# A selective-scan phase: decays ahead of the other activations, and the norms' small operations on ScalarE

## The chip, the cores and the metric

The kernel runs on one core of a Trainium2 chip. Its time is device microseconds of one execution; 3507.34 us is the median of three (3504.86 to 3509.22) before the change. Engines are named TensorE (PE in the rows, PEld for its weight loads), VectorE (DVE), ScalarE (ACT), GpSimd (POOL) and SyncE (SP, which issues most DMAs). SBUF is the working memory, PSUM the accumulator memory.

## The reference, cut to what matters

The program is a small language model over 32 sequences of 256 tokens with width 192: token mixing, attention and MLP, then a Mamba block beside a graph convolution, then a mixture of experts. The change touches the Mamba part alone:

```python
xn = layernorm(x)                                   # the first norm
x_gcn = xn @ gcn_w + gcn_b + conv7(xn)
xm, z = split(xn @ m_in_w); xm = silu(conv4(xm))
dt, B, C = split(xm @ m_xproj_w); dt = softplus(dt @ m_dt_w + m_dt_b)
dA  = exp(dt[..., None] * A)                        # the decays
dBx = dt[..., None] * B * xm[..., None]
h_t = dA_t * h_{t-1} + dBx_t                        # the scan, 16 states a channel
y = (sum_n h * C + m_D * xm) * silu(z)
mo = y @ m_out_w
g = sigmoid(x_gcn @ gate_gcn_w + mo @ gate_mamba_w + biases)
out = layernorm((g * x_gcn + (1 - g) * mo) @ out_w + out_b + xn)   # the second norm
```

## The kernel before, in words

The 8192 tokens are cut into 16 blocks of 512 (two sequences). In the scan phase each block is 24 steps: 384 channels times 16 states are 24 groups of 2 x 128 rows, and a step scans one group over both sequences, a tile of 128 x 1024. All engines run written-out loops over blocks and steps (`body_pe`, `body_act`, `body_dve`, `body_gp`, `body_sp`), each engine takes its instructions strictly in the order written, and semaphores alone tie them together. A body works on three blocks at once: the scan of block i, the front of block i+1 (norm, projections, convolution, softplus) and the back of block i-1 (gate, output projection, second norm).

A step k goes so. GpSimd multiplies u = dt * xm by B (dBx, `dbx_step`, L778) into one of six buffers `hb`, three steps ahead. ScalarE writes exp(dt * A) into a pair of PSUM banks (`decay`, L1464), two steps ahead; the banks 0 to 1 and 2 to 3 alternate, so decay k waits until step k-2 has been used, and zeroes the first column of each sequence anew (`reset`, L1443) where the scan has written over it. VectorE scans (`scan_dve`, L1879): decay from PSUM, dBx from `hb`. Then h is multiplied by C: on VectorE (L1885) at 18 steps, where the scan's result lies in PSUM, and on GpSimd (`hc_gp_step`, L783) at the six steps of `ON_POOL`, where the scan writes into `hb`. TensorE sums over the states (`state_sum`, L1260) and with that frees the buffer of `hb`; after eight steps VectorE adds the skip term (`y_dve`, L1870).

In `body_act` the decay of step k+2 stands at the end of step k, behind everything else that ScalarE does in that step. Step 11 holds silu of xm, tanh of the gate (two halves, behind `gate_pe` of TensorE), silu of z and the halving of the gate; steps 14 and 15 hold softplus as abs, exp and ln. ScalarE's functions come in tables; a load (ACT_TABLE_LOAD) stands where the next function needs another one.

The norms go over three engines. VectorE takes mean and variance (bn_stats, bn_aggr), adds eps (L1797, L1798 for the first norm, L1860 for the second), GpSimd raises to the power -1/2 (`rs_c_step`, L746, and `root_o`, L753), VectorE forms -mean * rstd (`nb_dve`, L1804, and `nbo_dve`, L1864), and ScalarE applies both (`xn_act`, L1478, and `onorm_act`, L1561).

## Time and profile before

| | |
|---|---|
| median of three executions | 3507.34 us |
| the profiled execution, and its span from first to last instruction | 3513.94 us, 3512.1 us |
| busy in the span: TensorE, VectorE, ScalarE, GpSimd | 2845.4 (81%), 2009.4 (57%), 1398.5 (40%), 1997.7 (57%) us |
| busy from 800 to 2600 us (scan phase): the same | 1422.56, 1527.66, 913.60, 1436.15 us of 1800 |
| instructions that the profile shows for the phase | 384 scans (16 blocks of 24), 288 products on VectorE, 96 on GpSimd |

An engine's busy time is the union of its instructions; register, branch and semaphore instructions and the issue of DMAs are not counted. An instruction that stands waiting inside the engine counts as busy. Idle time is put down to the instruction whose semaphore came last.

### The profile page before, as it was taken

The page shows a single profiled execution, that of the slowest core. Times are in us where ns is not written, and L with a number is a line of the kernel's source. Part 1 is how long each engine was busy: PE and PEld are TensorE (multiplying, and loading weights), DVE is VectorE, ACT ScalarE, POOL GpSimd, SP SyncE. Part 2 cuts the span into 40 slices and gives each one's busy share as a digit, 9 for nine tenths or more (in the row PEclk, how much of TensorE's full clock was granted, in tenths as well). Part 3 has the DMA queues.
Part 4 walks back from the last instruction along what each step waited for, and adds up shares of the span by engine and source line. Part 5 has one row for each costly group of instructions (what it writes and reads, how often), then busy time and mean ns, then how long its engine had stood idle before and what let it go on. Part 6 is the DMA issues. An engine that isn't in the chain of part 4 may idle for free. (4 is left out here: it accounts for less than half of the span.)

```text
span 3512.1 us, 45024 instructions
## 1 busy us (share of the span) xinstructions
PE 2845.4 (81%) x12060; PEld 1612.5 (46%) x12061; DVE 2009.4 (57%) x3188; ACT 1398.5 (40%) x2445; POOL 1997.7 (57%) x1133
## 2 busy tenths in 40 slices
PE   4679999847877887787878787878766669999998
PEld 3557777611222221222212221222125669999998
DVE  2212332249789878888898888888847721111111
ACT  1212222235555555455545454455423323333332
POOL 5401111137788877887779777877857733333333
PEclk8869999958888888888888888888875589999999
DMA  4300000023213321223213221222213367776675
GB/s 118 94 14 14 13 13 13 10 78 111 94 49 102 102 92 62 98 90 102 84 66 102 93 99 48 98 95 81 76 50 109 103 159 162 162 162 163 163 164 117
DMA packets 182580, 318.20 MB, mean 91 GB/s; under 512 B 29828, under 2 KB 84765, under 8 KB 182278
## 3 DMA queue, kind: packets, MB, share of 16 engines
q1 hardware_dynamic: 153734, 285.28, 26.8%
q0 software_dynamic: 28800, 32.40, 5.0%
q8 instruction: 18, 0.29, 0.0%
q14 instruction: 28, 0.23, 0.0%
HBM read 245.60 MB, written 59.48 MB: 87 GB/s over the span
## 5 line engine op out<-in xcount | busy, mean ns | idle before, releaser
L778 POOL TENSOR_TENSOR arena<-arena 128x1024 f32<-128x1024 f32 x336 | 787.0, 2355 | 150.5 <-PE ps L1260 150.5
L1879 DVE TENSOR_TENSOR_SCAN ps<-ps,arena 128x1024 f32<-128x1024 f32 x288 | 658.5, 2286 | 222.7 <-ACT ps L1464 210.7
L1260 PE MATMUL ps<-arena,fold 128*32 128x512 f32 x1536 | 465.3, 693 | 343.6 <-DVE arena L1870 194.2
L1464 ACT ACTIVATE ps<-arena,nega 128x510 f32<-128x510 f32 x768 | 492.0, 673 | 24.6 <-DVE arena L1879 17.3
L708 POOL DMA_INDIRECT out_dram<-arena x136 | 212.0, 1559 | 466.2 <-DMA out_dram<-arena 233.0
L1205 PE MATMUL ps<-arena,wconv 128*96 128x512 f32 (+1 forms) x704 | 413.7, 706 | 2.1 <-DVE arena L1820 2.1
L959 PE MATMUL ps<-arena 96*128 96x128 f32 x3264 | 388.2, 276 | 0.0
L959 PEld LDWEIGHTS ps<-arena 96*128 96x128 f32 x3264 | 384.0, 193 | 0.0
L1260 PEld LDWEIGHTS ps<-arena,fold 128*32 128x32 f32 x1536 | 61.8, 115 | 676.2 <-issue 403.8
L1885 DVE TENSOR_TENSOR arena<-ps,arena 128x1024 f32<-128x1024 f32 x288 | 352.6, 1224 | 11.0
L1405 ACT ACTIVATE arena<-ps 128x768 f32<-128x768 f32 x136 | 110.2, 810 | 453.9 <-PE ps L959 453.9
L975 PE MATMUL ps<-arena 128*128 x1632 | 287.5, 326 | 0.0
L783 POOL TENSOR_TENSOR arena<-arena 128x1024 f32<-128x1024 f32 x96 | 225.5, 2349 | 97.5 <-DVE arena L1879 97.4
L1443 ACT ACTIVATE ps<-arena 128x4 f32<-128x4 f32 x289 | 49.7, 172 | 567.6 <-DVE arena L1885 567.0
L975 PEld LDWEIGHTS ps<-arena 128*128 128x128 f32 x1632 | 261.8, 190 | 0.0
L1205 PEld LDWEIGHTS ps<-arena,wconv 128*96 128x96 f32 (+1 forms) x704 | 112.9, 186 | 307.3 <-issue 293.9
L729 POOL TENSOR_TENSOR arena<-arena,exps_half 128x4 f32<-128x4 f32 x32 | 32.4, 1011 | 386.2 <-DVE arena L1747 386.2
L1927 DVE TENSOR_SCALAR arena<-ps,arena 128x192 f32<-128x192 f32 x136 | 56.8, 418 | 335.0 <-PE ps L975 335.0
L1879 DVE TENSOR_TENSOR_SCAN arena<-ps,arena 128x1024 f32<-128x1024 f32 x96 | 218.9, 2280 | 0.0
L1763 DVE TENSOR_TENSOR arena<-arena,ps 128x768 f32<-128x768 f32 x16 | 15.3, 955 | 278.2 <-PE ps L1089 278.2
L1111 PE MATMUL ps<-arena 96*128 96x512 f32 x384 | 170.0, 592 | 1.1 <-ACT arena L1423 1.1
L1918 DVE COPY arena<-arena 128x1 f32<-128x1 f32 x136 | 20.4, 150 | 255.8 <-DMA out_dram<-arena 241.4
(250 smaller groups left out, 4436.7 us busy)
## 6 DMA issues: line engine op xcount, KB each, us to landing
arena<-w_dram SPq DMA_DIRECT2D x136, 576.0 KB, 4.6
arena<-dt_scratch SPq DMA_DIRECT2D x192, 256.0 KB, 3.0
arena<-u_scratch SPq DMA_DIRECT2D x192, 256.0 KB, 3.5
arena<-bc_scratch SPq DMA_DIRECT2D x120, 256.0 KB, 3.7
arena<-slots_scratch SPq DMA_DIRECT2D x136, 97.0 KB, 3.3
dt_scratch<-arena SPq DMA_DIRECT2D x48, 256.0 KB, 3.6
...
```

The lines of the kernel that those rows point to most:

```text
L708: gp.indirect_dma_start(out=out, out_offset=bass.IndirectOffsetOnAxis(ap=tok_s[j], axis=0), in_=ys[j], in_offset=None, compute_op=ALU.add) ...
L778: nc.gpsimd.tensor_tensor(hb[k % HRING], ub[q % 2], Bb[j][m].unsqueeze(1).broadcast_to([P, 2, BT]), ALU.mult)\
L783: nc.gpsimd.tensor_tensor(hb[k % HRING], hb[k % HRING], Cb[j][k % GROUPS].unsqueeze(1).broadcast_to([P, 2, BT]), ALU.mult)\
L959: last = nc.tensor.matmul(ps[:, 2 * j + f // 3, (f % 3) * P:(f % 3 + 1) * P], w, xT[j][:, k, :], start=(k == 0), stop=(k == KT - 1))
L975: ins = nc.tensor.matmul(ps[:, 5 + h, 0:D], hTs[h][:, f, :], w, start=(f == 0), stop=(f == FT - 1))
L1111: last = nc.tensor.matmul(ps[:, 6 + f % 2, :], w0[:, k, f * P:(f + 1) * P], x2T[:, k, :], start=(k == 0), stop=(k == KT - 1))
L1205: last = nc.tensor.matmul(ps[0:KP, 7, :], wconv[0:rows, r, m * KP:(m + 1) * KP], xnT[j][0:rows, k, :, tap:tap + SEQ], start=(r == 0), stop ...
L1260: last = nc.tensor.matmul(ps[r:r + 32, 4, :], fold[:, :], hb[k % HRING][:, s, :], start=(m == 0), stop=(m == GROUPS - 1))
L1405: nc.scalar.activation(hTs[j].rearrange("p (a b) t -> p a (b t)", b=3), ps[:, 2 * j:2 * j + 2, 0:3 * P], ACT.Silu).then_inc(e_silu.sem, 1)
L1464: last = nc.scalar.activation(ps[:, b + s, :].rearrange("p (s t) -> p s t", s=SPB)[:, :, 1:SEQ], dtb[q % 2][:, s, :].rearrange("p (s t) -> ...
L1879: V.tensor_tensor_scan(out=buf if k in ON_POOL else da, data0=da, data1=buf, initial=0.0, op0=ALU.mult, op1=ALU.add).then_inc(scan.sem, 1)
L1885: V.tensor_tensor(hb[k % HRING], ps[:, b:b + 2, :], Cb[j][m].unsqueeze(1).broadcast_to([P, 2, BT]), ALU.mult).then_inc(hc.sem, 1)
```

## The change

Four things are moved. (1) Six other steps have their product on GpSimd, and four of these, 5, 8, 13 and 16 (`SPARE`), take their decay in a third buffer: two rows of `up_`, in SBUF, which later hold u of the next block. The other 20 steps alternate over the PSUM banks as before, so a decay waits for the last step with the same home (`decay_before`). (2) In `body_act` the decays now stand at the head of a step, and a decay of `SPARE` one step earlier still. Exp and Ln share one table, loaded by name at two places. (3) The eps and -mean * rstd operations of both norms go to ScalarE (`var_c_act`, `nb_c_act`, and `var_o_act`, `nb_o_act` of the same kind). (4) On VectorE y stands right behind the scan of steps 8, 16 and 0, ahead of product and convolution; TensorE issues all in_proj of the next block in step 8, z in steps 2, 5 and 6, and the rest of gcn in step 0; GpSimd has fuse in step 14, the second norm's power in 19, behind the gating of y, and the tails in 22 and 23.

```diff
-ON_POOL = (3, 7, 11, 15, 19, 23)
+ON_POOL = (1, 5, 8, 13, 16, 20)
+SPARE = (5, 8, 13, 16)
...
+def decay_home(k):
+    return 4 if k in SPARE else 2 * (sum(n not in SPARE for n in range(k)) % 2)
+def decay_before(k):
+    n = (k - 1) % STEPS
+    while decay_home(n) != decay_home(k):
+        n = (n - 1) % STEPS
+    return n
...
+        spare = up_[:, 0:2, :]
...
+                gp.wait_ge(scan.sem, scan.at(i - 1, SPARE[-1] + 1))
...
-                if back and k == 12:
+                if back and k == 14:
                     fuse_gp(gp, i - 1)
                 if front and k == 18:
                     u_gp(gp, i + 1, 1 - j, 2)
                 if k == 19:
                     yz_gp(gp, i, j, 0)
-                if back and k == 18:
+                if back and k == 19:
                     root_o(gp, i - 1)
-                if back and k >= 21:
-                    tail_gp(gp, i - 1, k - 21)
+                if back and k == 22:
+                    tail_gp(gp, i - 1, 0)
+                if back and k == 23:
+                    tail_gp(gp, i - 1, 1)
+                    tail_gp(gp, i - 1, 2)
...
-                if k in (2, 4, 5):
-                    in_proj(pe, i, j, (2, 4, 5).index(k), z=True)
+                if k in (2, 5, 6):
+                    in_proj(pe, i, j, (2, 5, 6).index(k), z=True)
                 if front:
                     if k == 5:
                         transposes_c(pe, i + 1)
-                    if k == 7:
-                        in_proj(pe, i + 1, 1 - j, 0)
-                        in_proj(pe, i + 1, 1 - j, 1)
                     if k == 8:
-                        in_proj(pe, i + 1, 1 - j, 2)
+                        for f in range(DT3):
+                            in_proj(pe, i + 1, 1 - j, f)
...
+        def decay_buf(k):
+            b = decay_home(k)
+            return spare if k in SPARE else ps[:, b:b + 2, :]
+        def reset(act, k):
+            nc.scalar.activation(decay_buf(k).rearrange("p a (s t) -> p a s t", s=SPB)[:, :, :, 0:1],
                                  zero4.rearrange("p (a s t) -> p a s t", a=2, s=SPB), ACT.Copy)
-        def decay(act, i, k, first=False):
+        def decay(act, i, k):
             q, m = divmod(k, GROUPS)
-            b = 2 * (k % 2)
-            before = (k - DA_AHEAD) % STEPS
+            before = decay_before(k)
+            ib = i if before < k else i - 1
             if before in ON_POOL:
-                if k >= DA_AHEAD:
-                    act.wait_ge(scan.sem, scan.at(i, before + 1))
-                else:
-                    act.wait_ge(scan.sem, scan.at(i - 1, before + 1))
+                act.wait_ge(scan.sem, scan.at(ib, before + 1))
             else:
-                product_done(act, i, k - DA_AHEAD)
-            if first or before not in ON_POOL:
-                reset(act, b)
+                product_done(act, ib, before)
+            if k == SPARE[0]:
+                for f in range(2):
+                    act.wait_ge(stored[f].sem, stored[f].at(i))
+            if k == SPARE[0] or before not in ON_POOL:
+                reset(act, k)
             if m == 0:
                 act.wait_ge(dt_spread[q % 2].sem, dt_spread[q % 2].at(i, 32 * (q // 2 + 1)))
+            buf = decay_buf(k)
             for s in range(2):
                 c = (2 * q + s) % 4 * GROUPS * DT3 + (q // 2) * GROUPS + m
-                last = nc.scalar.activation(ps[:, b + s, :].rearrange("p (s t) -> p s t", s=SPB)[:, :, 1:SEQ],
+                last = nc.scalar.activation(buf[:, s, :].rearrange("p (s t) -> p s t", s=SPB)[:, :, 1:SEQ],
                                             dtb[q % 2][:, s, :].rearrange("p (s t) -> p s t", s=SPB)[:, :, 1:SEQ],
                                             ACT.Exp, scale=nega[:, c:c + 1])
             last.then_inc(da_ready.sem, 1)
+        def exp_ln_table(act):
+            nc.scalar.preload_act_table_set("natural_log_exp_and_others")
+        def var_c_act(act, i):
+            act.wait_ge(mv_c.sem, mv_c.at(i))
+            act.wait_ge(rs_c.sem, rs_c.at(i - 1))
+            nc.scalar.activation(pvC[:, 0, :], mvC[:, :, 1], ACT.Identity, bias=eps1)
+            nc.scalar.activation(pvC[:, 1, :], mvC[:, :, 1], ACT.Identity, bias=eps2, scale=1.0 + EPS).then_inc(pv_c.sem, 1)
+        def nb_c_act(act, i, j):
+            act.wait_ge(rs_c.sem, rs_c.at(i))
+            nc.scalar.activation(nrsC, rsC[j][:, 1, :], ACT.Copy, scale=-1.0).then_inc(nrs_c.sem, 1)
+            act.wait_ge(nrs_c.sem, nrs_c.at(i))
+            for t in range(TPB):
+                last = nc.scalar.activation(nbC[:, t:t + 1], mvC[:, t, 0:1], ACT.Identity, scale=nrsC[:, t:t + 1])
+            last.then_inc(nb_c.sem, 1)
...
+            exp_ln_table(act)
...
+                ahead = k + DA_AHEAD
+                if ahead < STEPS:
+                    if ahead not in SPARE:
+                        decay(act, i, ahead)
+                    if ahead + 1 in SPARE:
+                        decay(act, i, ahead + 1)
+                elif front:
+                    decay(act, i + 1, ahead - STEPS)
                 if back:
                     if k == 0:
                         rs_x_act(act, i - 1, 1 - j)
                     if k == 2:
                         gcn_act(act, i - 1, 1)
-                    if k == 4:
-                        mo_act(act, i - 1)
                 if front:
+                    if k == 1:
+                        var_c_act(act, i + 1)
+                    if k == 2:
+                        nb_c_act(act, i + 1, 1 - j)
                     if k == 3:
                         xn_act(act, i + 1, 1 - j, (0, 1))
                     if k == 4:
                         xn_act(act, i + 1, 1 - j, (2, 3))
                     if k == 6:
                         xnT_act(act, i + 1, 1 - j)
-                if k in (4, 5, 6):
-                    z_act(act, i, k - 4)
+                if back and k == 4:
+                    mo_act(act, i - 1)
+                if k in (4, 5, 7):
+                    z_act(act, i, (4, 5, 7).index(k))
                 if k == 11:
                     if front:
                         xm_silu_act(act, i + 1, 1 - j)
+                    z_silu_act(act, i)
                     if back:
                         tanh_act(act, i - 1)
-                    z_silu_act(act, i)
-                    if back:
-                        half_act(act, i - 1)
+                    exp_ln_table(act)
+                if back and k == 13:
+                    half_act(act, i - 1)
                 if front:
                     if k == 13:
                         low_act(act, i + 1)
...
                         softplus_act(act, i + 1, 1)
                 if k == 19:
                     gcn_act(act, i, 0)
+                if back and k == 18:
+                    var_o_act(act, i - 1)
                 if back and k == 20:
+                    nb_o_act(act, i - 1)
+                if back and k == 21:
                     onorm_act(act, i - 1)
-                if k + DA_AHEAD < STEPS:
-                    decay(act, i, k + DA_AHEAD)
-                elif front:
-                    decay(act, i + 1, k + DA_AHEAD - STEPS)
...
+            dve.wait_ge(nb_c.sem, nb_c.at(i - 1))
+            dve.sem_inc(s_alone, 1)
...
-            dve.wait_ge(mv_c.sem, mv_c.at(i))
-            dve.wait_ge(rs_c.sem, rs_c.at(i - 1))
-
-            V.tensor_scalar(pvC[:, 0, :], mvC[:, :, 1], EPS, None, ALU.add)
-            V.tensor_scalar(pvC[:, 1, :], mvC[:, :, 1], 1.0 + EPS, EPS * EPS, ALU.mult, ALU.add)\
-                .then_inc(pv_c.sem, 1)
-
-        def nb_dve(dve, i, j):
-            dve.wait_ge(rs_c.sem, rs_c.at(i))
-            dve.wait_ge(xn_c.sem, xn_c.at(i - 1))
-            V.scalar_tensor_tensor(out=nbC, in0=mvC[:, :, 0], scalar=-1.0, in1=rsC[j][:, 1, :],
-                                   op0=ALU.mult, op1=ALU.mult).then_inc(nb_c.sem, 1)
...
-            dve.wait_ge(mv_o.sem, mv_o.at(i))
-            V.tensor_scalar(veO, mvO[:, :, 1], EPS, None, ALU.add).then_inc(ve_o.sem, 1)
-
-        def nbo_dve(dve, i):
-            dve.wait_ge(rs_o.sem, rs_o.at(i))
-            V.scalar_tensor_tensor(out=nbO, in0=mvO[:, :, 0], scalar=-1.0, in1=rsO, op0=ALU.mult, op1=ALU.mult)\
-                .then_inc(nb_o.sem, 1)
...
-            b, m = 2 * (k % 2), k % GROUPS
             dve.wait_ge(dbx.sem, dbx.at(i, k + 1))
             dve.wait_ge(da_ready.sem, da_ready.at(i, k + 1))
-            da, buf = flat(ps[:, b:b + 2, :]), flat(hb[k % HRING])
+            da, buf = flat(decay_buf(k)), flat(hb[k % HRING])
             V.tensor_tensor_scan(out=buf if k in ON_POOL else da, data0=da, data1=buf, initial=0.0,
                                  op0=ALU.mult, op1=ALU.add).then_inc(scan.sem, 1)
-            if k not in ON_POOL:
-                if k == 0:
-                    dve.wait_ge(bc_loaded.sem, bc_loaded.at(i))
-                dve.wait_ge(scan.sem, scan.at(i, k + 1))
-                V.tensor_tensor(hb[k % HRING], ps[:, b:b + 2, :], Cb[j][m].unsqueeze(1).broadcast_to([P, 2, BT]),
-                                ALU.mult).then_inc(hc.sem, 1)
+        def product_dve(dve, i, j, k):
+            if k == 0:
+                dve.wait_ge(bc_loaded.sem, bc_loaded.at(i))
+            dve.wait_ge(scan.sem, scan.at(i, k + 1))
+            V.tensor_tensor(hb[k % HRING], decay_buf(k), Cb[j][k % GROUPS].unsqueeze(1).broadcast_to([P, 2, BT]),
+                            ALU.mult).then_inc(hc.sem, 1)
         def body_dve(dve, i, j, front=True, back=True):
             for k in range(STEPS):
                 scan_dve(dve, i, j, k)
+                if k in (8, 16):
+                    y_dve(dve, i, j, k // 8 - 1)
+                if k not in ON_POOL:
+                    product_dve(dve, i, j, k)
                 if front:
                     if k == 0:
                         norm_c(dve, i + 1)
-                    if k == 2:
-                        nb_dve(dve, i + 1, 1 - j)
                     if k in (8, 9, 10):
                         conv_dve(dve, i + 1, 1 - j, k - 8)
                     if k == 16:
                         dt_dve(dve, i + 1, 0)
                         dt_dve(dve, i + 1, 1)
                 if back:
-                    if k == 1:
+                    if k == 0:
                         y_dve(dve, i - 1, 1 - j, 2)
                     if k == 17:
                         out_dve(dve, i - 1, front)
                     if k == 18:
                         var_o_dve(dve, i - 1)
-                    if k == 20:
-                        nbo_dve(dve, i - 1)
-                if k in (9, 17):
-                    y_dve(dve, i, j, k // 8 - 1)
```

ScalarE in step 11 of a block in the loop. L1500 and L1504 are silu of xm and of z, L1546 tanh, L1551 half, L1464 the decay, L1443 its reset, L1510 the copy of the dt, B and C rows. Before:

```order
L1500 ACT_TABLE_LOAD
L1500 ACTIVATE arena<-arena 128x1536
L1546 ACTIVATE arena<-ps,vc 96x512 x2
L1504 ACTIVATE arena<-arena 128x1536
L1551 ACTIVATE arena<-arena 96x1024
L1464 ACT_TABLE_LOAD
L1464 ACTIVATE ps<-arena,nega 128x2x255 x2
```

Now (L1469 reset, L1491 decays 12 and 13, L1561 and L1565 silu, L1607 tanh, L1497 the load by name):

```order
L1469 ACTIVATE ps<-arena 128x4
L1491 ACTIVATE ps<-arena,nega 128x2x255 x2
L1478 REGISTER_ALU
L1491 ACTIVATE arena<-arena,nega 128x2x255 x2
L1560 ISA
L1561 ACT_TABLE_LOAD
L1561 ACTIVATE arena<-arena 128x1536
L1565 ACTIVATE arena<-arena 128x1536
L1604 ISA
L1607 ACTIVATE arena<-ps,vc 96x512 x2
L1497 ACT_TABLE_LOAD
```

Two decays stand ahead of the first load, one of them into SBUF (arena), and half has gone to a later step.

VectorE from the aggregation of the first norm in step 0 to scan 3, in the same loop. L1879 is a scan, L1885 a product, L1870 y. Before:

```order
L1792 BN_AGGR arena<-arena 128x2 x4
L1795 REGISTER_ALU
L1797 TENSOR_SCALAR arena<-arena 128x4
L1798 TENSOR_SCALAR arena<-arena 128x4
L1876 REGISTER_ALU
L1879 SCALAR_TENSOR_TENSOR ps<-ps,arena 128x1024
L1885 TENSOR_TENSOR arena<-ps,arena 128x1024
L1869 ISA
L1870 SCALAR_TENSOR_TENSOR arena<-arena,vc,ps 128x512
```

Now, from the same place (L1933 is y, L1941 a scan, L1949 a product):

```order
L1873 BN_AGGR arena<-arena 128x2 x4
L1932 ISA
L1933 SCALAR_TENSOR_TENSOR arena<-arena,vc,ps 128x512
L1938 REGISTER_ALU
L1941 SCALAR_TENSOR_TENSOR arena<-ps,arena 128x1024
```

The two operations after the aggregation are gone, y stands in their place, and scan 1 writes to SBUF, since its product is now GpSimd's.

VectorE from scan 7 to y, now. Before, every scan there reads ps and arena, and y stands behind the second convolution:

```order
L1941 SCALAR_TENSOR_TENSOR ps<-ps,arena 128x1024
L1949 TENSOR_TENSOR arena<-ps,arena 128x1024
L1938 REGISTER_ALU
L1941 SCALAR_TENSOR_TENSOR arena<-arena 128x1024
L1933 SCALAR_TENSOR_TENSOR arena<-arena,vc,ps 128x512
```

The scan of step 8, `arena<-arena`, has both inputs in SBUF, and y follows it at once.

## Rows read from the trace of the kernel before

**Rows 1.** Windows, twelve blocks: us; busy PE, PEld, DVE, ACT, POOL; clock; DMA

```profile
867.10:2242.30 1375.20, 1091.95 (x2729) 296.85 (x2728) 1187.67 (x1008) 713.03 (x1260) 1109.62 (x526) 0.86 0.26 88
```

**Rows 2.** Groups by line, VectorE, twelve blocks: busy us, mean ns, idle before

```profile
L1879 DVE TENSOR_TENSOR_SCAN ps<-ps,arena 128x1024 f32<-128x1024 f32 x216 | 493.8, 2286 | 155.6 <-ACT ps L1464 155.4 <-POOL arena L778 0.2
L1885 DVE TENSOR_TENSOR arena<-ps,arena 128x1024 f32<-128x1024 f32 x216 | 264.5, 1224 | 8.2
...
L1804 DVE SCALAR_TENSOR_TENSOR arena<-arena 128x4 f32<-128x4 f32 x12 | 47.9, 3989 | 3.0 <-POOL arena L746 3.0
...
L1870 DVE SCALAR_TENSOR_TENSOR arena<-arena,vc,ps 128x512 f32<-128x512 f32 x36 | 26.5, 736 | 0.0
L1798 DVE TENSOR_SCALAR arena<-arena 128x4 f32<-128x4 f32 x12 | 24.2, 2018 | 0.0
...
L1797 DVE TENSOR_SCALAR arena<-arena 128x4 f32<-128x4 f32 x12 | 14.3, 1189 | 1.0
...
L1860 DVE TENSOR_SCALAR arena<-arena 128x4 f32<-128x4 f32 x12 | 2.0, 170 | 0.4
```

**Rows 3.** Waits, twelve blocks: who waited for whom, us in total, times, longest

```profile
DVE ps L1879 <- ACT ps L1464: 155.4, 45, 7.4
...
POOL arena L778 <- PE ps L1260: 113.3, 16, 10.3
...
POOL arena L783 <- DVE arena L1879: 73.4, 32, 4.3
...
POOL arena L753 <- DVE arena L1860: 41.8, 12, 3.8
...
POOL arena L806 <- ACT arena L1551: 31.2, 12, 3.5
```

**Rows 4.** Groups by line, ScalarE, the same twelve blocks

```profile
L1464 ACT ACT_TABLE_LOAD x24 | 30.8, 1283 | 0.4
...
L1500 ACT ACTIVATE arena<-arena 128x1536 f32<-128x1536 f32 x12 | 17.8, 1483 | 4.5 <-DVE arena L1820 4.5
...
L1500 ACT ACT_TABLE_LOAD x12 | 15.4, 1283 | 0.2
L1526 ACT ACT_TABLE_LOAD x12 | 15.4, 1283 | 0.2
...
L1556 ACT ACTIVATE arena<-arena 128x4 f32<-128x4 f32 x12 | 2.3, 188 | 0.0
```

**Rows 5.** Timeline, steps 8 to 13: start, us, instruction, [idle before, releaser]

```profile
1698.61 2.30 DVE L1879 TENSOR_TENSOR_SCAN ps<-ps,arena 128x1024 f32<-128x1024 f32 x1 [2.54 <-ACT ps L1464]
...
1705.15 2.29 DVE L1879 TENSOR_TENSOR_SCAN ps<-ps,arena 128x1024 f32<-128x1024 f32 x1
...
1712.56 1.92 PE L1260 MATMUL ps<-arena,fold 128*32 128x512 f32 x4 [8.65 <-DVE arena L1870]
...
1726.07 0.68 ACT L1546 ACTIVATE arena<-ps,vc 96x512 f32<-96x512 f32 x1 [3.85 <-PE ps L1236]
...
1731.88 2.30 DVE L1879 TENSOR_TENSOR_SCAN ps<-ps,arena 128x1024 f32<-128x1024 f32 x1 [7.29 <-ACT ps L1464]
```

**Rows 6.** Timeline, VectorE and GpSimd around L1804 in two blocks

```profile
1220.47 1.22 DVE L1804 SCALAR_TENSOR_TENSOR arena<-arena 128x4 f32<-128x4 f32 x1 [0.42 <-POOL arena L746]
...
1675.37 1.30 POOL L792 TENSOR_TENSOR arena<-arena 128x512 f32<-128x512 f32 x1
1675.46 5.83 DVE L1804 SCALAR_TENSOR_TENSOR arena<-arena 128x4 f32<-128x4 f32 x1 [0.43 <-POOL arena L746]
1676.59 4.69 POOL L778 TENSOR_TENSOR arena<-arena 128x1024 f32<-128x1024 f32 x2
...
1683.58 2.35 POOL L783 TENSOR_TENSOR arena<-arena 128x1024 f32<-128x1024 f32 x1 [2.30 <-DVE arena L1879]
```

**Rows 7.** Line L1804 in the whole trace: duration min, median, max in ns

```profile
L1804 DVE SCALAR_TENSOR_TENSOR arena<-arena x16: 164/4572/5835, 708.6 to 2377.5; 128x4 f32<-128x4 f32 x16
```

**Rows 8.** Groups by line, GpSimd, the same twelve blocks

```profile
L778 POOL TENSOR_TENSOR arena<-arena 128x1024 f32<-128x1024 f32 x251 | 588.1, 2356 | 113.3 <-PE ps L1260 113.3
```

35 lines of the change are left out of this document (26 added, 9 removed).

## Prediction

> **What bounds the kernel now.** I read the page first (VectorE is busy for 57% of the span, GpSimd for 57%, TensorE for 81%, which is no answer yet), then the stages: the change touches the scan phase alone. Next I took a stretch of twelve equal blocks in it: 1375.2 us, 114.6 us a block; TensorE's 1091.95 us busy are 91 a block there, VectorE's 1187.67 us are 99.0, GpSimd's 1109.62 are 92.5, ScalarE's 713.03 are 59.4 [rows 1]. So VectorE is the engine nearest to full and idles 15.6 us a block. The list of waits says for what: 155.4 us in twelve blocks, 12.95 a block, are scans that wait for a decay from ScalarE; the longest wait is 7.4 us [rows 3]. Last I asked what of VectorE's 99 us is work. Of three 128x4 operations of the first norm (L1797, L1798, L1804), which should cost what the same size costs in L1860, 0.17 us, the busy time is 14.3 + 24.2 + 47.9 = 86.4 us in twelve blocks, 7.2 a block [rows 2]. They are not computing; they wait for something that the list of waits doesn't name.
>
> What they wait for is seen by laying GpSimd's rows beside them. L1804 starts at 1675.46 and ends at 1681.29; GpSimd runs from 1675.37 to 1681.28 without a break, and then idles until a scan ends at 1683.5 [rows 6]. In another block the same instruction ends after 1.22 us, about one GpSimd operation of the half size (1.30 us at 1675.37) [rows 6]. L1804 reads two tensors in SBUF. The scans, which read the decay from PSUM and only the other input from SBUF, take 2.286 us however busy GpSimd is [rows 2]. So in this trace a VectorE instruction with two SBUF inputs gets in only when GpSimd pauses, or by luck between two of its instructions: of L1804's 16 runs the median is 4.57 us and the longest 5.84 [rows 7], two to three GpSimd operations of 2.36 [rows 8].
>
> **The change part by part.**
>
> Removed from VectorE: the three operations, 7.2 us a block, and the two of the second norm, L1860 with 0.17 us [rows 2] and L1864, which I take as equal, 0.3 a block. VectorE's work falls from 99.0 to 91.5.
>
> Added to ScalarE: 3 operations for variances and 10 for the scaled means, 13 of the size of L1556, 0.19 us each [rows 4], 2.5 us a block; and of four table loads a block (24 + 12 + 12 in twelve blocks, 1.28 us each [rows 4]) two go, -2.6. ScalarE's sum stays at 59 of 114 us. Its order counts more. The wait of 7.29 us before scan 13, at 1731.88, is a chain: the decay came after silu, both tanh, another silu, half and a table load, and the second tanh stood 3.85 us waiting for TensorE's gate [rows 5]. The gate was late since TensorE's state sum at 1712.56 had waited 8.65 us for VectorE's y, which stood behind a convolution [rows 5]. Now y stands ahead of it, and decays 12 and 13 ahead of silu. ScalarE then has one load, two silu of 1.48 [rows 4], two tanh of 0.68 [rows 5], the other load and decay 14 (about 1.5): 1.28 + 2.96 + 1.36 + 1.28 + 1.5 = 8.4 us, while VectorE has scans 11 to 13 and two products, 3 x 2.286 + 2 x 1.224 = 9.3 us. So the 12.95 us go. If they stayed in part, that cover of 0.9 us would be what failed. New waits on ScalarE: for the power on GpSimd in steps 2 and 20 (behind it xn, decay 6, decay 23) and for scan 5 ahead of decay 8 (behind it z, xnT). Each of these decays is issued at least one scan earlier than VectorE asks for it, and each power is finished before, by the walk below; I cost them at nothing.
>
> Steps moved on TensorE (in_proj, z, the rest of gcn) and GpSimd (fuse, root, tails) add no instruction; SP's stores keep their order, and decay 5's wait for the stores of a block earlier is some 30 us old. GpSimd's new wait for scan 16 stands behind its own product of scan 16, so it costs nothing.
>
> New: the four scans 5, 8, 13 and 16 read the decay from SBUF, hence two SBUF inputs. No row shows a scan of that form. Below, it costs what the others do, 2.286 us (not less: a scan is 2.286 us into PSUM in rows 2 and the elements are the same). Above, it waits as L1804 at its worst, 5.84 us, each time, 23 us a block; and GpSimd stands still during the scan. I take the behaviour of L1804, since the form of the operands is the same and only the length differs: it gets in when GpSimd stops, and at one in four of the borders between two GpSimd instructions (in 16 runs of L1804 I count 21 such borders at which it stood waiting; 5 let it in; the rows show one of each).
>
> All four are steps whose product is GpSimd's own, and GpSimd waits for the scan before that product. So at the latest when it arrives there it stops, and the scan gets in. Between these four meeting points I add both engines. GpSimd, with 2.32 us an instruction from start to start (2.36 less the overlap; [rows 8]), from the scan's end to the next meeting: 5 to 8, product, three dBx, diff: 11.6 us. 8 to 13, product and five dBx: 13.9. 13 to 16, product, three dBx, two of fuse: 14.0. 16 to the next block's 5, the rest: 92.5 - 39.5 = 53.0. VectorE, an ordinary step being scan and product, 3.5, and a convolution 3.0 (the step from 1698.61 to 1705.15 is 6.54; [rows 5]): 5 to 8: 6.9. 8 to 13: y 0.7 [rows 2], three convolutions, four steps: 23.7. 13 to 16: 6.9. 16 to 5: about 91.5 - 37.5 - 4 x 2.29 = 44.8.
>
> If both meet every time, a block is 11.6 + 23.7 + 14.0 + 53.0 + 4 x 2.29 = 111.5 us. GpSimd is then the engine that sets the pace from scan 13 through to scan 8, and stands only while VectorE convolves. When scan 8 gets in early, what GpSimd still has ahead of it moves beside the convolutions, where it has 23.7 - 13.9 = 9.8 us to spare. By one border in four, and one or two borders for each of scans 5 and 8 at 2.3 us, that is about 2 us. With 0.5 for semaphores I get 110.0 us a block, 4.6 less.
>
> Sum: 15 blocks' worth (the first and last of 16 lack one side each) x 4.6 = 69 us. The profiled execution took 3513.94 us, its span 3512.1; 3513.94 - 69 = 3445, and that execution is 6.6 above the median of 3507.34: 3438 us. With the share of borders between none and one half (111.5 to 107.5, plus 0.5) its own range is 3408 to 3468.
>
> **Rivals.** First, the scan gets in at the first border. Walking the same segments with that, scan 5 enters with 4.6 us of GpSimd's work still ahead, scan 8 with about 9, and the block is 111.5 - 9 + 0.5 = 103; 15 x 11.6 = 174 us less: 3333. For it: L1797 (two-port form, no second tensor) has a mean of 1.19 us, about one half of a GpSimd operation, so it mostly got in at the first border [rows 2]. Against it: L1804's median. The Trainium skill (page "SBUF — State Buffer", section "Who interferes with whom") says that a VectorE instruction with two SBUF inputs contends with a GpSimd one that reads SBUF, and that whoever comes second is blocked until the first finishes; by that rule each scan would wait for one instruction and this rival's time would stand. The trace agrees that there is a lock; the 5.83 us across three GpSimd instructions [rows 6] do not agree with one.
>
> Second, a long scan does not contend at all. Then GpSimd may lag by three steps, and I add what VectorE waits for dBx on the way from 16 to 5 (about 6 us): 91.5 + 6 + 1.5 = 99, 15 x 15.6 = 234 less: 3273. For it: no row shows the form. Against it: every 128x4 case of it.
>
> Third, slower. GpSimd becomes the chain, so its own waits count in full, which cost nothing before. Today they are 113.3 for the state sums, 73.4 for scans, 41.8 before the power of the second norm and 31.2 for half, in twelve blocks [rows 3]. The state sums' goes with y, the scans' is in the segments. The last two, 73.0 / 12 = 6.1 us a block, run through ScalarE's queue, and one of them has a hop more than before. If they stay and scan 8 never enters early: 111.5 + 0.5 + 6.1 = 118.1, 3.5 more than now, 15 x 3.5 = 52: 3560. It decides from 2.6 us a block on. Against it: GpSimd comes later to both (fuse two steps, the power one step and one gating operation later), so the answers should lie ready.
>
> **How the numbers follow.** My forecast 0.52, first border 0.20, no contention 0.09, slower 0.19. Faster by over 0.2% (7 us, about what a measurement of this kernel can tell from no change): 0.52 + 0.20 + 0.09 less 0.03, where small waits that I left out eat the forecast's 4.6 us a block, = 0.78; within 0.2%: 0.05 (that 0.03 and 0.02 of the third rival); slower 0.17. A range from 3330 to 3545 leaves out no contention and a part of the slower case.
>
> **What would show it.** The three small operations gone, and VectorE's wait for decays near nothing. The scans that read SBUF alone: longer than 2.29 us in the record, with a mean near 4 if I am right, near 3 for the first border, 2.29 for no contention; GpSimd idle or stretched beside each. GpSimd's waits for half and for the second norm's variance under 2 us a block. If the long waits appear on ScalarE or TensorE instead, my walk of the queues was wrong, not the price of the scan.

## The result, and the profile after

The changed kernel takes 3430.15 us (median of 4 runs, 3427.45 to 3430.59) and the kernel before, run beside it, 3508.28 us (4 runs, 3504.86 to 3509.96): a ratio of 0.9777, 95% interval 0.976 to 0.9794. The profiled execution took 3430.51 us, with a span of 3428.6 us. In the steady part of the scan phase a block takes 109.2 us where it took 114.6 [rows 1]; 110.0 was forecast.

Busy time of each engine, from the head of the page:

```profile
PE 2843.1 (83%) x12060; PEld 1633.6 (48%) x12061; DVE 1943.7 (57%) x3110; ACT 1399.4 (41%) x2637; POOL 2085.4 (61%) x1133
```

VectorE keeps its 57% of a shorter span and GpSimd rises from 57 to 61%. The groups tell more, first of VectorE and then of GpSimd, over the whole trace: line, engine, operation, out<-in, shapes, count | busy us, mean ns of one | idle us just before, by releaser.

```profile
L1941 DVE TENSOR_TENSOR_SCAN ps<-ps,arena 128x1024 f32<-128x1024 f32 x288 | 657.4, 2283 | 71.6 <-ACT ps L1491 56.3 <-POOL arena L799 15.2
L1941 DVE TENSOR_TENSOR_SCAN arena<-arena 128x1024 f32<-128x1024 f32 x64 | 192.8, 3013 | 2.2 <-POOL arena L799 2.2
L1886 DVE TENSOR_SCALAR arena<-ps,vc 128x512 f32<-128x512 f32 x48 | 38.6, 804 | 34.7 <-PE ps L1199 34.7
L1933 DVE SCALAR_TENSOR_TENSOR arena<-arena,vc,ps 128x512 f32<-128x512 f32 x48 | 35.5, 740 | 112.6 <-PE ps L1285 112.4
L1913 DVE SCALAR_TENSOR_TENSOR arena<-H,arena,ps 128x192 f32<-128x192 f32 x64 | 22.2, 409 | 53.7 <-PE ps L1271 53.7
...
L799 POOL TENSOR_TENSOR arena<-arena 128x1024 f32<-128x1024 f32 x336 | 838.3, 2512 | 29.3 <-PE ps L1285 29.1
L804 POOL TENSOR_TENSOR arena<-arena 128x1024 f32<-128x1024 f32 x96 | 225.6, 2350 | 123.2 <-DVE arena L1941 123.1
```

The three small operations [rows 2] are gone from VectorE, and its wait for decays is down to 56.3 us in 16 blocks from 155.4 in twelve [rows 3]. The scans with two SBUF inputs are the group arena<-arena: 3.01 us each, against 2.28 of those with a decay in PSUM. GpSimd's dBx rows grew from 2356 ns [rows 8] to 2512. And waits stand on VectorE that were not there: 112.4 us ahead of y (0.0 before, [rows 2]), 53.7 ahead of the out projection's rows.

One steady block shows where these stand, and what hangs on what. Timeline of VectorE, then of GpSimd, then of TensorE: start us, us, instruction, [idle before, releaser].

```profile
1956.50 2.29 DVE L1941 TENSOR_TENSOR_SCAN ps<-ps,arena 128x1024 f32<-128x1024 f32 x1
...
1974.94 3.68 DVE L1941 TENSOR_TENSOR_SCAN arena<-arena 128x1024 f32<-128x1024 f32 x1
...
1986.23 2.30 DVE L1941 TENSOR_TENSOR_SCAN ps<-ps,arena 128x1024 f32<-128x1024 f32 x1 [4.16 <-ACT ps L1491]
...
1995.30 0.81 DVE L1886 TENSOR_SCALAR arena<-ps,vc 128x512 f32<-128x512 f32 x1 [1.46 <-PE ps L1199]
...
2018.35 2.28 DVE L1941 TENSOR_TENSOR_SCAN arena<-arena 128x1024 f32<-128x1024 f32 x1
...
2035.49 0.75 DVE L1933 SCALAR_TENSOR_TENSOR arena<-arena,vc,ps 128x512 f32<-128x512 f32 x1 [5.66 <-PE ps L1285]
...
2065.69 2.29 DVE L1941 TENSOR_TENSOR_SCAN ps<-ps,arena 128x1024 f32<-128x1024 f32 x1
...
1966.66 2.35 POOL L804 TENSOR_TENSOR arena<-arena 128x1024 f32<-128x1024 f32 x1
...
2020.71 2.36 POOL L804 TENSOR_TENSOR arena<-arena 128x1024 f32<-128x1024 f32 x1 [8.58 <-DVE arena L1941]
...
2075.83 2.35 POOL L804 TENSOR_TENSOR arena<-arena 128x1024 f32<-128x1024 f32 x1
...
1969.06 1.89 PE L1285 MATMUL ps<-arena,fold 128*32 128x512 f32 x4 [3.51 <-POOL arena L804]
1971.51 2.08 PE L1197 MATMUL ps<-arena,win_wdt 128*128 128x512 f32 x2 [0.55 <-ACT arena L1594]
1973.51 2.07 PE L1199 MATMUL ps<-arena,win_wdt 64*128 64x512 f32 x2
1975.52 1.92 PE L1285 MATMUL ps<-arena,fold 128*32 128x512 f32 x4
1977.37 6.37 PE L1248 MATMUL ps<-arena,wmo 128*96 128x512 f32 x12
```

Scan 0 starts at 1956.50 and at 2065.69: 109.2 us. Followed along the links with the least idle time, the block closes on itself. GpSimd waits for scan 13, then works almost without a pause from its product of step 13 (2020.71) to the end of its product of step 1 (2075.83 + 2.35 = 2078.2): 57.5 us. The same product a block earlier ends at 1969.0; TensorE has waited 3.51 us for it and goes on through the state sum, z's projection (L1197, L1199) and mamba_out (L1248) to 1983.7: 14.7 us. Behind mamba_out come copies, z's other projections and the convolution's own, and VectorE's convolution starts at 1995.3, after waiting: 11.6 us. From there to the end of scan 13 (2020.6) VectorE does not wait: 25.3 us. Sum 57.5 + 14.7 + 11.6 + 25.3 = 109.1. Four marks that come round once a block always add up to the block; what makes these pieces a loop is that in each of them one engine hardly pauses. The same four stretches, from the product of step 1 on: us; busy PE, PEld, DVE, ACT, POOL; granted clock; DMA.

```profile
1969.00:1983.70 14.70, 14.09 (x28) 3.63 (x29) 12.96 (x7) 8.50 (x22) 14.70 (x8) 0.65 0.13 45
1983.70:1995.30 11.60, 11.43 (x42) 3.50 (x42) 6.71 (x5) 9.58 (x18) 11.60 (x5) 1.00 0.28 90
1995.30:2020.70 25.40, 21.43 (x50) 5.50 (x49) 24.95 (x22) 13.32 (x20) 15.28 (x7) 0.93 0.12 42
2020.70:2078.20 57.50, 46.18 (x115) 14.45 (x114) 48.65 (x48) 27.91 (x58) 57.12 (x28) 0.85 0.37 127
```

TensorE is busy for 14.09 of the first 14.70 us and for 11.43 of the next 11.60, VectorE for 24.95 of 25.40, GpSimd for 57.12 of 57.50. This loop was drawn up from the trace after the result. The forecasts of the first three experiments still name an earlier drawing, which ran through y and the out projection; from the graph convolution's copy on they use the one given here. The rivals are that VectorE sets the pace and each of its stalls is worth what its row shows, and that the port does: that a scan with two SBUF inputs and GpSimd's rows hold each other up (3.01 us a scan and 2512 ns a row, above).

### The profile page after: what moved, and what is told of

It is laid out like the page before. It is cut to its first block and busy times, and to the rows that moved or that the text cites. A ratio compares the mean times of both kernels' runs of the same rounds, so it can differ in the third digit from the quotient of the medians.

```text
span 3428.6 us, 45221 instructions
## 1 busy us (share of the span) xinstructions
PE 2843.1 (83%) x12060; PEld 1633.6 (48%) x12061; DVE 1943.7 (57%) x3110; ACT 1399.4 (41%) x2637; POOL 2085.4 (61%) x1133
## 5 line engine op out<-in xcount | busy, mean ns | idle before, releaser
L799 POOL TENSOR_TENSOR arena<-arena 128x1024 f32<-128x1024 f32 x336 | 838.3, 2512 | 29.3 <-PE ps L1285 29.1
L1941 DVE TENSOR_TENSOR_SCAN ps<-ps,arena 128x1024 f32<-128x1024 f32 x288 | 657.4, 2283 | 71.6 <-ACT ps L1491 56.3
L1285 PE MATMUL ps<-arena,fold 128*32 128x512 f32 x1536 | 435.3, 675 | 134.1 <-POOL arena L804 85.6
L1230 PE MATMUL ps<-arena,wconv 128*96 128x512 f32 (+1 forms) x704 | 403.6, 692 | 87.8 <-ACT arena L1594 66.0
L1491 ACT ACTIVATE ps<-arena,nega 128x510 f32<-128x510 f32 x640 | 410.7, 673 | 58.3 <-DVE arena L1941 49.9
L1949 DVE TENSOR_TENSOR arena<-ps,arena 128x1024 f32<-128x1024 f32 x288 | 352.6, 1224 | 11.0
L804 POOL TENSOR_TENSOR arena<-arena 128x1024 f32<-128x1024 f32 x96 | 225.6, 2350 | 123.2 <-DVE arena L1941 123.1
L1469 ACT ACTIVATE ps<-arena 128x4 f32<-128x4 f32 x288 | 49.7, 173 | 587.9 <-DVE arena L1949 587.2
L1941 DVE TENSOR_TENSOR_SCAN arena<-arena 128x1024 f32<-128x1024 f32 x64 | 192.8, 3013 | 2.2 <-POOL arena L799 2.2
```

Source lines behind the costliest of these rows:

```text
L799: nc.gpsimd.tensor_tensor(hb[k % HRING], ub[q % 2], Bb[j][m].unsqueeze(1).broadcast_to([P, 2, BT]), ALU.mult)\
L804: nc.gpsimd.tensor_tensor(hb[k % HRING], hb[k % HRING], Cb[j][k % GROUPS].unsqueeze(1).broadcast_to([P, 2, BT]), ALU.mult)\
L1230: last = nc.tensor.matmul(ps[0:KP, 7, :], wconv[0:rows, r, m * KP:(m + 1) * KP], xnT[j][0:rows, k, :, tap:tap + SEQ], start=(r == 0), stop ...
L1285: last = nc.tensor.matmul(ps[r:r + 32, 4, :], fold[:, :], hb[k % HRING][:, s, :], start=(m == 0), stop=(m == GROUPS - 1))
L1491: last = nc.scalar.activation(buf[:, s, :].rearrange("p (s t) -> p s t", s=SPB)[:, :, 1:SEQ], dtb[q % 2][:, s, :].rearrange("p (s t) -> p ...
L1941: V.tensor_tensor_scan(out=buf if k in ON_POOL else da, data0=da, data1=buf, initial=0.0, op0=ALU.mult, op1=ALU.add).then_inc(scan.sem, 1)
```

## Experiments

Each edit is on the changed kernel unless it says otherwise; ratios are to the kernel before, run on the same chip. The runs were spread over several chips, on which the kernel before took 3504 to 3515 us, so that a few us between two runs say nothing. The pieces of the loop, means over ten blocks, in us (a block from scan 0 to scan 0, its pieces between the ends of scan 13, so that their sum can differ from it by up to 0.3):

```
                              block   scan 13 to  to end of   to the     to end of
                                      product 1   mamba_out   conv.      scan 13
changed kernel                109.4      57.8        14.4       11.7       25.3
third buffer for 13, 16       106.6      57.9        11.8       11.6       25.3
y late                        109.0      57.6        14.4       11.6       25.3
mamba_out's copies late       109.2      57.6        14.7       11.6       25.3
norms back on VectorE         112.6      59.0        16.7       11.6       25.3
graph convolution's copy      108.3      57.9        12.8       12.6       25.3
product 1 ahead of dBx 4      109.2      55.9        15.8       12.4       25.3
third buffer for 5, 8         113.1      60.6        14.7       12.5       25.3
copy, and buffer for 13, 16   106.5      57.8        11.8       11.6       25.3
the same, dBx 17 early        107.4      56.8        13.8       11.6       25.4
the same, product 1 early     105.8      56.2        11.5       12.8       25.4
```

That the pieces add up is no evidence, as said; the table shows which piece a change moved. The last one, VectorE's convolutions, stayed as it was in every run.

**Third buffer for steps 13 and 16 alone.**

```
-SPARE = (5, 8, 13, 16)
+SPARE = (13, 16)
```

> The changed kernel (3430 us) with the third decay buffer for steps 13 and 16 alone; steps 5 and 8 go back to PSUM, so no scan of two SBUF inputs runs beside GpSimd's rows. Theory of the port: the scans of steps 5 and 8 fall from 3.82 and 3.47 us to 2.28, GpSimd's rows beside them from up to 4.4 us to 2.36, and VectorE's 2.7 us per block come off: 3430 - 15 x 2.7 = 3390 us. Theory of the loop (the period is set by the chain mamba_out, z, convolution, x_proj, state sums, y, out projection, norm, and VectorE's stalls are its slack): the scans get as short, the waits for the state sums and the convolution's rows grow by the same 2.7 us, 3430 us within 8. Theory that the buffer was what freed the decays: scans 5 to 8 wait for ScalarE again, up to the 9 us per block that were gained on that wait, 3430 to 3560 us.

Measured: 3383.85 us, ratio 0.9625 (0.9605 to 0.9645), 46 us under the changed kernel's 3430. VectorE's and GpSimd's groups:

```profile
L1941 DVE TENSOR_TENSOR_SCAN ps<-ps,arena 128x1024 f32<-128x1024 f32 x288 | 657.6, 2283 | 57.6 <-ACT ps L1491 41.8 <-POOL arena L799 15.7
...
L1941 DVE TENSOR_TENSOR_SCAN arena<-arena 128x1024 f32<-128x1024 f32 x32 | 75.8, 2368 | 0.0
...
L799 POOL TENSOR_TENSOR arena<-arena 128x1024 f32<-128x1024 f32 x336 | 787.3, 2364 | 32.5 <-PE ps L1285 32.5
```

The scans of steps 5 and 8 are short again, GpSimd's rows too (2512 to 2364 ns), and the decays come no later (41.8 us of waits): there the third buffer bought nothing. The time is the port theory's. But by the table 2.6 of the 2.8 us a block come out of the piece with mamba_out, where the loop runs through TensorE and not through a scan. And the edit does a second thing: on ScalarE, decay 5 no longer stands ahead of the graph convolution's copy, for which z's projection (L1197) had waited 0.55 us. Whether it was the port was thus open, until the run on the graph convolution's copy.

**y late.** y and softplus' rows behind product 17 instead of behind scan 16.

```
-                if k in (8, 16):
+                if k == 8:
...
+                if k == 17:
+                    y_dve(dve, i, j, 1)
```

> The changed kernel with y of the second third and softplus' two last rows on VectorE put behind product 17 instead of behind scan 16. If each stall of VectorE is worth its row: the 5.7 us wait for the state sums falls to about 1.6 us (state sum 15 ends at 2035.4, product 17 would end at 2033.4), 15 x 4.1 = 61 us, 3369 us. If the loop through the out projection sets the pace: its start moves only by 1.2 us (softplus' rows end at 2036.2 instead of 2037.4), the wait ahead of the out rows grows from 2.4 to about 4.6 us, 15 x 1.2 = 18 us, 3412 us.

Measured: 3433.91 us, 0.9773 (0.9756 to 0.979): nothing, less even than the loop's 18 us.

```profile
L1933 DVE SCALAR_TENSOR_TENSOR arena<-arena,vc,ps 128x512 f32<-128x512 f32 x48 | 35.6, 742 | 56.3 <-PE ps L1285 56.0
L1913 DVE SCALAR_TENSOR_TENSOR arena<-H,arena,ps 128x192 f32<-128x192 f32 x64 | 22.2, 409 | 104.5 <-PE ps L1271 104.5
```

The wait ahead of y halves, 112.4 to 56.0 us, and the wait ahead of the out rows grows by about as much, 53.7 to 104.5. The out projection, which I had put into the loop for this run, isn't in it: GpSimd reaches the norm's steps behind it without waiting for them, but for once in 16 blocks (8.8 us).

**mamba_out's copies late.** mo_act and the first z_act behind decays 7 and 8.

```
-                if back and k == 4:
+                if back and k == 5:
                     mo_act(act, i - 1)
```

> The changed kernel with mamba_out's two copies and the first copy of z on ScalarE put behind decays 7 and 8 instead of ahead of them. If each stall of VectorE is worth its row: scan 7's wait of 4.2 us for its decay goes to nothing, 15 x 4.2 = 62 us, 3368 us. If the loop sets the pace: mamba_out on TensorE ends when it did, the projection for the convolution starts when it did, and the wait for it and for y's state sums grows from 2.3 to about 6.4 us: 3430 us within 8.

Measured: 3428.5 us, 0.9755 (0.9736 to 0.9773): nothing.

```profile
L1943 DVE TENSOR_TENSOR_SCAN ps<-ps,arena 128x1024 f32<-128x1024 f32 x288 | 657.2, 2282 | 19.0 <-POOL arena L799 19.0
L1943 DVE TENSOR_TENSOR_SCAN arena<-arena 128x1024 f32<-128x1024 f32 x64 | 204.1, 3190 | 1.9 <-POOL arena L799 1.9
L1935 DVE SCALAR_TENSOR_TENSOR arena<-arena,vc,ps 128x512 f32<-128x512 f32 x48 | 35.8, 746 | 142.5 <-PE ps L1285 142.2
```

No scan waits for a decay any more, and the 56 us are in y's wait (142.2), the out rows' and the longer scans. The two stalls of VectorE that were tried are slack in this kernel: the theory that each is worth its row has fallen twice.

**Norms back on VectorE** (the third part of the change undone: var_c, nb_c, var_o and nb_o as before).

```
+            V.tensor_scalar(pvC[:, 0, :], mvC[:, :, 1], EPS, None, ALU.add)
...
-                        var_c_act(act, i + 1)
...
-                        nb_c_act(act, i + 1, 1 - j)
```

> The changed kernel with both norms' small operations put back on VectorE (the third part of the change undone). If they cost what their rows cost before, 7.5 us per block: 3430 + 15 x 7.5 = 3542 us. If the stalls that VectorE has behind them now (4.2 us at scan 7, 5.7 us at y) take them in: the three of the first steps vanish in scan 7's wait, and the two behind step 18 cost 1 to 3 us per block, 3445 to 3475 us. On the port: each of the five waits for the end of a GpSimd row, or for several.

Measured: 3474.68 us, 0.9894 (0.9875 to 0.9913): 45 us, not 112, at the upper end of the second theory.

```profile
L1871 DVE SCALAR_TENSOR_TENSOR arena<-arena 128x4 f32<-128x4 f32 x16 | 19.5, 1220 | 11.0 <-POOL arena L767 11.0
...
2003.42 2.08 PE L1197 MATMUL ps<-arena,win_wdt 128*128 128x512 f32 x2 [2.45 <-ACT arena L1594]
```

The operation that answers to L1804, L1871 here, takes 1.22 us where it took 3.99 [rows 2]: its length depends on the GpSimd rows that happen to stand beside it. What is lost is lost in the loop: GpSimd's piece grows by 1.2 us and TensorE's by 2.3, in which z's projection waits 2.45 us for a copy of ScalarE that stands behind later scans and decays.

**The graph convolution's copy first.** gcn_act ahead of decays 4 and 5 in ScalarE's step 2.

```
+                if back and k == 2:
+                    gcn_act(act, i - 1, 1)
                 ahead = k + DA_AHEAD
```

> The changed kernel (3430 us) with the second copy of the graph convolution on ScalarE put ahead of decays 4 and 5 in its step 2. Theory of the loop (hc of step 1, z's first projection, mamba_out, the convolution's rows, scan 13, then GpSimd up to hc of step 1 again): z's projection no longer waits 0.6 us for that copy, TensorE's clock rises as early as it does in the kernel with two spare buffers, and the piece from hc of step 1 to the end of mamba_out falls from 14.7 to 11.3 us: 15 x 3.1 = 47 us, 3383 us, with the scans of steps 5 and 8 as long as before (3.8 and 3.5 us). Theory of the port: those scans and the rows stretched beside them are what the two-buffer kernel saved, and nothing of it is touched here: 3430 us within 8.

Measured: 3412.09 us, 0.9706 (0.9672 to 0.974): 18 us where the loop gave 47 and the port none. TensorE in a block of it:

```profile
1961.34 1.92 PE L1285 MATMUL ps<-arena,fold 128*32 128x512 f32 x4 [6.56 <-POOL arena L804]
1963.19 1.83 PE L1197 MATMUL ps<-arena,win_wdt 128*128 128x512 f32 x2
1964.94 1.12 PE L1199 MATMUL ps<-arena,win_wdt 64*128 64x512 f32 x2
...
1966.98 5.39 PE L1248 MATMUL ps<-arena,wmo 128*96 128x512 f32 x12
...
1977.74 1.05 PE L1285 MATMUL ps<-arena,fold 128*32 128x512 f32 x4 [1.00 <-POOL arena L804]
```

The wait for the copy is gone, and in this block the clock rises inside z's projection (1.83, then 1.12 us for two matmuls, where the changed kernel had 2.08 and 2.07). So the piece falls to 11.1 us here; in six of the ten blocks it stays near 13.9. The last row fits the port: the state sum of step 5 waits 1.00 us for GpSimd, whose four dBx rows ahead of it, beside a scan 5 of 4.43 us, took 11.28 us; unstretched, four take 9.29. The piece up to the convolution grows to 12.6 us in four blocks and to 14.5 in two others, a stretch that the loop theory had left fixed.

**Product 1 ahead of dBx 4** on GpSimd.

```
+                if k == 1:
+                    hc_gp_step(gp, i, j, k)
                 if k + DBX_AHEAD < STEPS:
```

> The changed kernel with GpSimd's hc of step 1 ahead of dbx of step 4 instead of behind it. Theory of the loop: GpSimd's piece from scan 13 to the end of hc of step 1 falls by one row, from 57.6 to 55.3 us, 15 x 2.3 = 35 us: 3395 us; more, down to 3350 us, if TensorE's idle time ahead of it is cut enough for its clock to stay up. If GpSimd's whole stretch from scan 13 through scan 8 sets the pace, as the prediction had it, the order within it is nothing: 3430 us. If scan 4 comes to wait for its late dbx: up to 2.3 us per block slower, 3465 us.

Measured: 3425.68 us, 0.9755 (0.9725 to 0.9784), within 0.2% of the changed kernel: the loop's 35 us did not come, and the number is that of the second theory. GpSimd's piece does fall by 1.8 us, and TensorE's grows by 1.4, as z's projection then waits for the same copy of ScalarE: 4.5 us lie between product 1 and it in six of ten blocks. This run does not tell the two theories apart; the one before it speaks against the second, since it moved nothing of GpSimd's and took 18 us off.

**Third buffer for steps 5 and 8 alone.**

```
-SPARE = (5, 8, 13, 16)
+SPARE = (5, 8)
```

> The changed kernel with the third decay buffer for steps 5 and 8 alone; 13 and 16 go back to PSUM. Theory of the loop: scan 16 no longer stands beside fuse's second row, that row falls from 4.2 to 2.4 us and the loop by 1.9 us: 3402 us, if the decays of steps 13 to 16 still come in time. If the third buffer was what freed them from the stretch of silu, tanh and the projections' copies: scans 13 to 16 wait for ScalarE again, 5 to 9 us per block, 3500 to 3560 us. Theory of the port (scans 5 and 8 are the whole price): 3430 us.

Measured: 3480.77 us, 0.9912 (0.988 to 0.9943), 51 us slower than the changed kernel; only the second theory had it slower, by 70 us or more.

```profile
L1941 DVE TENSOR_TENSOR_SCAN ps<-ps,arena 128x1024 f32<-128x1024 f32 x288 | 657.8, 2284 | 134.6 <-ACT ps L1491 119.6 <-POOL arena L799 15.0
...
L1941 DVE TENSOR_TENSOR_SCAN arena<-arena 128x1024 f32<-128x1024 f32 x32 | 135.4, 4231 | 0.0
```

The waits for decays double, 56.3 to 119.6 us. It is at steps 13 and 16 that the third buffer is worth its place; scans of steps 5 and 8 take 4.23 us each here.

**The kernel before, with the norms' small operations on ScalarE alone.**

```
+                    if k == 1:
+                        var_c_act(act, i + 1)
...
-                        nb_dve(dve, i + 1, 1 - j)
```

> The kernel before (3508 us) with one part of the change alone: both norms' small operations on ScalarE. If they are worth their rows, 7.5 us per block on VectorE: 3508 - 112 = 3396 us. If it is worth what undoing it cost in the changed kernel (2.8 us per block, 44 us): 3464 us. If VectorE's waits behind them were there anyway: 3508 us.

Measured: 3477.7 us, 0.9903 (0.9873 to 0.9933), 30 us. The scans of the kernel before, whole trace, and of this one:

```profile
L1879 DVE TENSOR_TENSOR_SCAN ps<-ps,arena 128x1024 f32<-128x1024 f32 x288 | 658.5, 2286 | 222.7 <-ACT ps L1464 210.7 <-POOL arena L778 11.9
```

```profile
L1908 DVE TENSOR_TENSOR_SCAN ps<-ps,arena 128x1024 f32<-128x1024 f32 x288 | 658.5, 2287 | 268.4 <-ACT ps L1467 256.7 <-POOL arena L781 11.7
L1899 DVE SCALAR_TENSOR_TENSOR arena<-arena,vc,ps 128x512 f32<-128x512 f32 x48 | 35.4, 738 | 36.1 <-PE ps L1263 36.1
```

VectorE's work fell by the full 7.3 us a block (98.97 to 91.72, means over twelve blocks); the block fell by 2.1. The rest is in the waits: 46 us more for decays, 36 us ahead of y, where there was none [rows 2].

**The copy first, and the third buffer for 13 and 16.** Both edits together.

> The changed kernel with both edits: the third buffer for steps 13 and 16 alone, and the graph convolution's second copy ahead of decays 4 and 5. Theory of the loop: 57.6 (GpSimd, scan 13 to hc of step 1) + 11.2 (to the end of mamba_out, its clock up early) + 11.6 + 25.3 = 105.7 us per block in every block, 3430 - 15 x 3.6 = 3376 us; the blocks with 12.6 to 14.5 us from mamba_out to the convolution that the copy's edit alone left are gone, as they come from GpSimd's rows stretched beside scans 5 and 8. If those longer stretches have another cause, no gain over the two edits alone: 3384 to 3412 us.

Measured: 3384.34 us, 0.9651 (0.9603 to 0.9699): not told apart from the two-buffer edit alone, whose ScalarE has no decay 5 ahead of the copy anyway. Against the copy's edit alone the stretches of 12.6 to 14.5 us are gone and the block falls from 108.3 to 106.5. So keeping scans 5 and 8 off the port is worth some 1.8 us a block, 27 us in all, once the copy no longer stands ahead: about half of it in the piece up to the convolution, where the stretched rows stood, and half in the piece with mamba_out, where two of ten blocks instead of six have the low clock (13.9 us). That the second half comes from the port is not shown. Both medians say the same (3412 to 3384 us), though their intervals overlap.

**dBx 17 early**, ahead of GpSimd's wait for scan 13; then **product 1 early** as well.

```
                     if k != 14:
                         dbx_step(gp, i, j, k + DBX_AHEAD)
+                    if k == 13:
+                        dbx_step(gp, i, j, k + DBX_AHEAD + 1)
```

> The same with GpSimd's dbx of step 17 ahead of hc of step 13, in the idle time that GpSimd has there (8.6 us in the changed kernel). Theory of the loop: its GpSimd piece falls by one row, 57.6 to 55.3 us, 103.4 us per block, 3341 us. If VectorE's own order sets the pace by then (91.5 us of work and the waits for y's and out's rows, 8 to 14 us), nothing or a part of it: 3376 to 3350 us.

Measured: 3400.63 us, 0.9698 (0.965 to 0.9746). GpSimd's piece is 55.7 to 55.9 us in half of the blocks, near the expected 55.3, and 56.7 to 58.2 in the others, and the clock stays low up to mamba_out in all ten (13.5 to 15.1 us at 0.61 to 0.69). The longer pieces have one cause in the trace. Two neighbouring blocks:

```profile
1240.49 5.48 PE L1218 MATMUL ps<-PT,win_wdt 13*128 13x512 f32 x6 [3.27 <-ACT PT L1574]
1256.21 2.49 POOL L843 TENSOR_TENSOR arena<-arena 128x512 f32<-128x512 f32 x2 [2.34 <-DVE arena L1899]
...
1349.44 1.98 PE L1218 MATMUL ps<-PT,win_wdt 13*128 13x512 f32 x4 [1.65 <-ACT PT L1574]
1351.73 1.30 PE L1218 MATMUL ps<-PT,win_wdt 13*128 13x512 f32 x2 [0.32 <-ACT arena L1585]
1362.78 2.50 POOL L843 TENSOR_TENSOR arena<-arena 128x512 f32<-128x512 f32 x2
```

In the first, dt's projection (L1218) runs at 1.2 GHz (granted clock 0.50, against 0.93 in the second), behind 3.27 us of idle time; the state sums ahead of y come later, y waits 7.69 us instead of 5.17, and softplus' rows (L1899) behind it are what GpSimd now waits for. With GpSimd's piece shortened, the wait ahead of y, slack in the changed kernel, lies on the loop.

> The same with hc of step 1 ahead of dbx of step 4 on GpSimd too. Theory of the loop: 55.3 falls to 53.0 us, 101.1 us per block, 3307 us, if nothing else is late. If TensorE's waits ahead of z's projection come from VectorE's scan 1 by then, or scan 4 comes to wait for its dbx: no gain over the run without it.

Measured: 3376.77 us, 0.9633 (0.9584 to 0.9683). The lowest median of all, but its interval covers that of the two-buffer edit (0.9625). The 69 us that the loop promised (3376 to 3307) did not come. GpSimd's piece was to fall to 53.0 us and averages 56.2, as it waits for softplus' rows in nine of ten blocks, up to 2.4 us each; and the stretch to the convolution grows to 12.9 us or more in eight of ten.

**The kernel before, decays at the head of each step alone.**

```
             for k in range(STEPS):
+                if k + DA_AHEAD < STEPS:
+                    decay(act, i, k + DA_AHEAD)
```

> The kernel before (3508 us) with one part of the change alone: each step's decay issued at the head of ScalarE's step instead of at its end, with the two buffers and the steps of GpSimd as they were. If the decay waits (12.95 us per block of VectorE) came from the order on ScalarE alone and are worth their rows: up to 15 x 13 = 195 us, 3313 us. If what lies between the decays there (silu, tanh, the table loads) still holds them back without a third buffer, about half goes: 3400 to 3440 us. If the waits are slack of a loop as in the changed kernel: 3508 us within 10, with other waits grown by as much.

Measured: 3541.8 us, 1.0098 (1.0071 to 1.0126): slower, which none of the three had.

```profile
L1879 DVE TENSOR_TENSOR_SCAN ps<-ps,arena 128x1024 f32<-128x1024 f32 x288 | 658.0, 2285 | 81.8 <-ACT ps L1464 69.6 <-POOL arena L778 12.3
...
L1817 DVE TENSOR_SCALAR arena<-ps,vc 128x512 f32<-128x512 f32 x48 | 38.6, 805 | 83.7 <-PE ps L1174 83.7
```

The waits for decays fall from 210.7 to 69.6 us, and the wait ahead of the convolution grows from 13.5 to 83.7. At the head of the step a decay waits for its buffer with everything behind it: ScalarE's waits of this kind for scans grow from 17.3 to 161.6 us. The head of the step alone, without the third buffer, is thus no gain.

## Why the prediction came out where it did

The time was forecast within 8 us, 110.0 us a block against 109.2, but out of terms of which several missed and offset each other.

*The norms' operations.* Priced right on VectorE (7.5 us a block; 7.3 measured in the kernel before) and wrong in what they bring: 2.1 us a block when they alone are moved, 3.2 when they alone are moved back. The forecast carried them whole into VectorE's segments.

*The decays' wait "goes".* It fell from 12.95 to 3.5 us a block (56.3 / 16). The cover of 0.9 us at steps 11 to 13 held; what is left in the steady blocks is scan 7, whose decay stands behind mamba_out's copies; that wait for TensorE is not among the new waits on ScalarE that I listed and costed at nothing. Making it vanish brought nothing.

*The price of a scan with two SBUF inputs.* This step failed. I took L1804's odds, one border in four (the trace has 20 such borders, not 21; five let it in), and a mean near 4; the mean is 3.01, near the 3 that I had given for the first border: 3.82 and 3.47 us at steps 5 and 8, 2.41 and 2.36 at 13 and 16. Of the 32 scans of steps 5 and 8 in the changed kernel 31 take at most 4.52 us, about what is left of one GpSimd row and the scan, and one takes 6.54. The Trainium skill (page "SBUF — State Buffer", section "Who interferes with whom") has the later of the two blocked until the other finishes; the trace of the changed kernel agrees with it for the scans, but for that 6.54 us, while L1804's 5.83 us [rows 6] do not, nor do five scans of 7.9 to 8.3 us in the runs with the copy first and with the third buffer for 5 and 8. The other half of the price, that GpSimd stands still during the scan, was in the sum with 4 x 2.29 us a block; its dBx rows are stretched by 51 us (838.3 in 336 rows against 787.3), 3.2 a block. Without scans 5 and 8 on the port the block fell by 1.8 us, once the copy stood first. Had the walk with the first border been right, 3333 us would have come; it was the walk that failed.

*The pace.* "GpSimd is then the engine that sets the pace from scan 13 through to scan 8" was half of it. GpSimd does work without a pause there, and scan 13 is the only long stop (8.6 us). But what hangs on it is not the next scan of mine that it meets; it is its product of step 1, behind which TensorE holds z's projection, mamba_out and the convolution. That way through TensorE, 26 us a block, is in no term of the sum. In the segments: 16 to 5 was given 53.0 us of GpSimd and took 54.3, with VectorE busy for 45.5 of it and the waits for y and out in the rest; 13 to 16 was given 14.0 and took 6.8; 5 to 8 11.6 and took 11.1, of which 4.2 are scan 7's wait; 8 to 13 23.7 and took 26.1. The four scans took 10.8 us instead of 9.2. I overcharged GpSimd between 13 and 16 by 7.2 us; 8 to 13, 16 to 5 and the scans took 5.3 us more than they were given, and 2 us had been taken off for scans that get in early. So the sum was right and its reason in part not; that these offset each other was luck.

*The slower rival.* The waits of GpSimd for half and for the second norm's variance, 6.1 us a block, went to nothing, as forecast.

What stays open: what decides in which blocks TensorE's clock is up early (below), what loop bound the kernel before, and what the parts that were not run alone are worth: the six other steps for GpSimd's products, and the reordered steps of TensorE and GpSimd. The loop has also been better at saying where a change shows than how much it brings: it gave 47, 35 and 69 us for the copy first, for product 1 early and for the last run, and 18, 4 and 8 came.

The best version that came out of this is the changed kernel with the third buffer for steps 13 and 16 alone: 3384 us, 0.9625 of the kernel before, one line from the changed one.
